# A two-layer transformer block on eight cores: exponentials over pairs of heads in the last steps, and the value product placed inside the next step's scores

## What was changed

In every step the value product moves to the middle of the next step's score blocks, where it followed the last of them. From step 21 of 32, when all maxima blocks have been issued, the score blocks come in pairs of heads: a pair fills two neighbouring banks (0 and 1, or 2 and 3), and one exponential of 128x1024 takes it out. `LEAD` goes from 3 to 4, so that four more maxima blocks are made ahead of the first step and the rows of each later group's maxima are ready a step earlier. The transposes of the first 128 features, their copy and their remainder move from behind the last step to the third step of the last group, and the late expert's gate and up products take banks 4 and 5 in place of 3 and 4.

```diff
--- before.py
+++ after.py
@@ -1218,7 +1218,7 @@
 HU = HG * QT * 2
 HM = HU // 2
 PER_STEP = HU // STEPS
-LEAD = 3
+LEAD = 4
 ROWS = 6 * HD
 
 SLOTS = ((0, 0), (1, 0), (2, 0), (0, 1), (1, 1), (0, 2))
@@ -1237,6 +1237,10 @@
 ORDER1 = list(range(CX, CX + SHARED)) + list(range(CX)) + list(range(CX + SHARED, C1))
 EARLY = SHARED + CX
 FILLS = (5, 6, 7, 8)
+PAIR = 2
+PAIRED = (NHG - 1) * STEPS - LEAD + 1
+SINGLE_BANKS = 3
+FEATURES_AT = 2
 GU_RING, DN_RING = 2, 3
 QKV_ORDER = [slice(n * D, (n + 1) * D) for n in (1, 2, 0)]
 
@@ -1322,7 +1326,7 @@
 
     def banks(i):
 
-        return ((2, 3), (0, 1))[i % 2] if i < EARLY else (3, 4)
+        return ((2, 3), (0, 1))[i % 2] if i < EARLY else (4, 5)
 
     def max_bank(g, u):
         return 3 + (g * HU + u) % 3
@@ -1372,12 +1376,15 @@
         SPARE.append(("turn", g - 1))
         if g < NHG - 1:
             SPARE.append(("maxima", g + 1))
+    SPARE.append(("features", 0))
     SPARE.append(("turn", NHG - 1))
     number = {task: n for n, task in enumerate(SPARE)}
 
     def tasks_at(hg, s):
         if s == 0 and hg:
             yield "turn", hg - 1
+        if s == FEATURES_AT and hg == NHG - 1:
+            yield "features", 0
         if s == STEPS - LEAD and hg < NHG - 1:
             yield "maxima", hg + 1
 
@@ -1386,6 +1393,27 @@
         ahead, u = divmod(PER_STEP * (s + LEAD), HU)
         g = hg + 1 + ahead
         return [(g, u + i) for i in range(PER_STEP)] if g < NHG else []
+
+    last_single = {n % SINGLE_BANKS: n + 1 for n in range(HG * PAIRED - SINGLE_BANKS, HG * PAIRED)}
+    single_left = {b: max(last_single.get(b, 0), last_single.get(b + 1, 0)) for b in (0, PAIR)}
+    pair_banks = sorted(single_left, key=single_left.get)
+
+    def blocks_at(t):
+
+        return HG if t < PAIRED else PAIR
+
+    def blocks_to(t, j):
+
+        return HG * min(t, PAIRED) + PAIR * max(t - PAIRED, 0) + j
+
+    def score_place(t, j):
+
+        if t < PAIRED:
+            n = HG * t + j
+            return j, 1, n % SINGLE_BANKS, n - SINGLE_BANKS + 1
+        m = PAIR * (t - PAIRED) + j
+        bank = pair_banks[m % 2]
+        return PAIR * j, PAIR, bank, HG * PAIRED + m - 1 if m >= 2 else single_left[bank]
 
     @block.sync
     def _(sp):
@@ -1647,10 +1675,14 @@
                 pe.wait_ge(qk_in[hg], 2 * len(SLOTS) * 16)
                 pe.wait_ge(ones_ok, hg + 1)
                 pe.wait_ge(m_in, (hg + 1) * 16)
-            n = (hg * STEPS + s) * HG + j
-            wait(pe, exp_ok, n - 2)
-            pe.matmul(ps[:, n % 3, :], k_stack[hg][0:ROWS + PART, j, s * P:(s + 1) * P],
-                      q_stack[hg][0:ROWS + PART, j, :], start=True, stop=True).then_inc(scores_ps, 1)
+            head, heads, bank, left = score_place(hg * STEPS + s, j)
+            wait(pe, exp_ok, left)
+            if (hg * STEPS + s, j) == (PAIRED, 0):
+                wait(pe, reduced, (NHG - 1) * HU - SECOND_AHEAD)
+            for n in range(heads):
+                ins = pe.matmul(ps[:, bank + n, :], k_stack[hg][0:ROWS + PART, head + n, s * P:(s + 1) * P],
+                                q_stack[hg][0:ROWS + PART, head + n, :], start=True, stop=True)
+            ins.then_inc(scores_ps, 1)
 
         def max_block(g, u):
             j, qt, kh = unit(u)
@@ -1664,7 +1696,7 @@
             t = hg * STEPS + s
             if s == 0:
                 wait(pe, o_out, hg)
-            pe.wait_ge(exp_ok, HG * (t + 1))
+            pe.wait_ge(exp_ok, blocks_to(t + 1, 0))
             for j in range(HG):
                 h = hg * HG + j
                 ins = pe.matmul(o_ps[32 * j:32 * j + VW, :], v_sb[:, s, h, :], probs[:, s % 2, j, :],
@@ -1677,6 +1709,9 @@
                 pe.wait_ge(o_out, arg + 1)
                 for t in range(QT):
                     ins = pe.transpose(spare[:, t * P:(t + 1) * P], o_sb[:, t * P:(t + 1) * P], ident[:])
+            elif task == "features":
+                attention_features(arg)
+                return
             else:
                 pe.wait_ge(split_ok, arg + 1)
                 ins = turned_maxima(spare)
@@ -1686,10 +1721,13 @@
 
             for t in range(QT):
                 ins = pe.transpose(ps[:, 7 - k, t * P:(t + 1) * P], att[:, t, k * P:(k + 1) * P], ident[:])
-            ins.then_inc(feature_ps, 1)
+            ins.then_inc(spare_ps if k == 0 else feature_ps, 1)
 
         def project(o, k):
-            pe.wait_ge(feature_lo, k + 1)
+            if k:
+                pe.wait_ge(feature_lo, 1)
+            else:
+                pe.wait_ge(spare_done, number["features", 0] + 1)
             for j in (2 * o, 2 * o + 1):
                 t, dst = slice(j * P, (j + 1) * P), acc(EARLY, j)
                 pe.matmul(dst, at_hi[:, k, t], wo_hi[:, k, :], start=(j % 2 == 0 and k == 0), stop=False,
@@ -1765,26 +1803,26 @@
         for hg in range(NHG):
             for s in range(STEPS):
                 units = max_units(hg, s)
-                for j in range(HG):
+                blocks = blocks_at(hg * STEPS + s + 1)
+                for j in range(blocks):
                     if s < STEPS - 1:
                         score_block(hg, s + 1, j)
                     elif hg < NHG - 1:
                         score_block(hg + 1, 0, j)
+                    if j == blocks // 2 - 1:
+                        weighted_values(hg, s)
                     if units:
                         max_block(*units[j])
-                weighted_values(hg, s)
                 for task, arg in tasks_at(hg, s):
                     spare_task(task, arg)
                 if hg == NHG - 1 and s < 2 * KD:
 
                     wait(pe, w_lo_ok, C1)
-                    wait(pe, reduced, (NHG - 1) * HU - SECOND_AHEAD)
                     gate_or_up(EARLY, s // KD, s % KD)
 
         spare_task("turn", NHG - 1)
         pe.wait_ge(turn_done, 1)
-        for k in range(KD):
-            attention_features(k)
+        attention_features(1)
         pe.wait_ge(wo_lo_ok, 1)
         for o in range(QT // 2):
             project(o, 0)
@@ -1840,10 +1878,11 @@
 
         def exponentials(hg, s):
             t = hg * STEPS + s
-            for j in range(HG):
-                act.wait_ge(scores_ps, HG * t + j + 1)
+            for j in range(blocks_at(t)):
+                head, heads, bank, _ = score_place(t, j)
+                act.wait_ge(scores_ps, blocks_to(t, j) + 1)
                 wait(act, pv_ok, t - 1)
-                act.activation(probs[:, s % 2, j, :], ps[:, (HG * t + j) % 3, :], ACT.Exp,
+                act.activation(probs[:, s % 2, head:head + heads, :], ps[:, bank:bank + heads, :], ACT.Exp,
                                scale=1.0 / HD ** 0.5).then_inc(exp_ok, 1)
 
         def take_out(hg):
@@ -1914,13 +1953,14 @@
                 exponentials(hg, s)
                 if s == 0 and hg:
                     take_out(hg - 1)
+                if s == FEATURES_AT + 1 and hg == NHG - 1:
+                    act.wait_ge(spare_ps, number["features", 0] + 1)
+                    act.activation(at_hi[:, 0, :], spare, ACT.Copy).then_inc(feature_hi, 1)
                 if s == STEPS - LEAD + 1 and hg < NHG - 1:
                     maxima_out(hg + 1)
         take_out(NHG - 1)
         silu_of(EARLY)
         act.wait_ge(feature_ps, 1)
-        act.activation(at_hi[:, 0, :], ps[:, 7, :], ACT.Copy).then_inc(feature_hi, 1)
-        act.wait_ge(feature_ps, 2)
         act.activation(at_hi[:, 1, :], ps[:, 6, :], ACT.Copy).then_inc(feature_hi, 1)
         hidden_high(EARLY)
 
@@ -2052,6 +2092,10 @@
             dve.tensor_tensor(dst.rearrange("p t (j d) -> p t j d", j=HG), src[:, :, :, 0:HD],
                               inv[:].rearrange("p t (j o) -> p t j o", o=1).broadcast_to([P, QT, HG, HD]),
                               ALU.mult).then_inc(turn_done if g == NHG - 1 else spare_done, 1)
+
+        def feature_rest(k, done):
+            dve.wait_ge(feature_hi, k + 1)
+            dve.tensor_tensor(at_lo[:, k, :], ps[:, 7 - k, :], at_hi[:, k, :], ALU.subtract).then_inc(done, 1)
 
         def add_experts(sem_out, bank_of, each=None):
             for h in range(TT // 2):
@@ -2138,11 +2182,11 @@
                 for task, arg in tasks_at(hg, s):
                     if task == "turn":
                         normalise_outputs(arg)
+                    elif task == "features":
+                        feature_rest(arg, spare_done)
         normalise_outputs(NHG - 1)
         product(EARLY)
-        for k in range(KD):
-            dve.wait_ge(feature_hi, k + 1)
-            dve.tensor_tensor(at_lo[:, k, :], ps[:, 7 - k, :], at_hi[:, k, :], ALU.subtract).then_inc(feature_lo, 1)
+        feature_rest(1, feature_lo)
         f = features(EARLY)
         dve.wait_ge(hid_hi_ok, C1)
         dve.tensor_tensor(hid_lo[f, EARLY % 2, :], hid[f, EARLY % 2, :], hid_hi[f, EARLY % 2, :],
```

## What the kernel has to compute

```python
qkv = jnp.einsum('bsd,ed->bse', x, w_qkv) + b_qkv
q, k, v = ...                                    # 16 heads of 16
scores = jnp.einsum('bhqd,bhkd->bhqk', q, k) / math.sqrt(HEAD_DIM)
probs = jax.nn.softmax(scores, axis=-1)
out = jnp.einsum('bhqk,bhkd->bhqd', probs, v)
return jnp.einsum('bsd,ed->bse', out, w_o) + b_o
```

## Where the time went without the edit

| what | us |
|---|---|
| measured, median of 3 runs (354.3 to 355.15) | 354.79 |
| the profiled execution's own time | 354.31 |
| its span, core 0 | 352.6 |
| TensorE busy | 309.5 |
| VectorE busy | 253.3 |
| ScalarE busy | 197.1 |
| value products of the 32 steps: first start to last start | 249.1 to 338.2 |
| from 255 us on: TensorE idle ahead of score blocks until the load of the maxima's rows landed | 0.7 |
| busy of 22 us from 268 us: TensorE / VectorE / ScalarE | 22.0 / 19.21 / 16.55 |

### Profiler output for the unedited kernel

How to read it: one execution, slowest core, us unless ns; L and a number is a source line. 1 busy time by engine, 2 the same in 40 slices (tenths; PEclk the granted TensorE clock), 3 DMA queues, 4 the chain that set the end, 5 groups by cost and what they waited for, 6 DMA issues and landing times.

```text
span 352.6 us, 5430 instructions; the slowest of 8 cores (350.2 to 352.6 us)
## 1 busy us (share of the span) xinstructions
PE 309.5 (88%) x1943; PEld 188.0 (53%) x1943; DVE 253.3 (72%) x398; ACT 197.1 (56%) x350; POOL 145.5 (41%) x142
## 2 busy tenths in 40 slices
PE   2297999999789997879878999998999999988966
PEld 0033466667458886768666787775232333222226
DVE  2666889999998798674857777876988888810032
ACT  3299985432544237476743334334878777777770
POOL 0252226754778993136557899862010010010000
PEclk9999999999969999998989999999999999999998
DMA  5999700000069000185599900000000000000001
GB/s 111 195 135 201 172 0 2 2 0 2 0 140 263 9 1 2 24 209 170 155 186 164 164 4 0 0 2 1 3 1 1 2 2 3 0 1 2 0 1 61
DMA packets 21334, 21.08 MB, mean 60 GB/s; under 512 B 3498, under 2 KB 18362, under 8 KB 21306
## 3 DMA queue, kind: packets, MB, share of 16 engines
q1 hardware_dynamic: 20874, 20.14, 25.9%
q0 software_dynamic: 432, 0.58, 1.9%
HBM read 18.36 MB, written 3.47 MB: 62 GB/s over the span
## 4 chain that ended last, share of the span: by engine, by line
PE 43%; DVE 9%; ACT 3%; issue 2%; DMA 1%; ACTq 0%; DVEq 0%
PE ps L1670 9%; PE ps L1652 8%; PE ps L1660 5%; PE ps L54 3%; PE ps L55 3%; PE ps L56 3%; PE ps L1582 2%; PE ps L1627 2%; PE ps L1629 2%; PE ps L1631 2%; ACT parts L1846 2%; DVE half_max L1952 1%; PE ps L1679 1%; DVE x_sb L1947 1%; DMA q_stack<-m_rows 1%
## 5 line engine op out<-in xcount | busy, mean ns | idle before, releaser
L1846 ACT ACTIVATE parts<-ps 128x512 f32<-128x512 f32 x128 | 65.8, 601 | 23.2 <-PE ps L1652 23.2
L2042 DVE TENSOR_REDUCE half_max<-ps 128x1 f32<-128x512 f32 x90 | 56.0, 682 | 8.2 <-PE ps L1660 8.0
L1652 PE MATMUL ps<-q_stack,k_stack 99*128 99x512 bf16 x128 | 45.3, 382 | 4.5 <-ACT parts L1846 3.2
L522 PE MATMUL ps<-mask,table 128*32 128x512 bf16 (+1 forms) x432 | 28.8, 387 | 11.5 <-DVE mask L965 11.3
L1952 DVE TENSOR_REDUCE half_max<-ps 128x1 f32<-128x512 f32 x38 | 26.1, 687 | 12.1 <-PE ps L1582 12.1
L1670 PE MATMUL ps<-parts,v_sb 128*32 128x512 f32 x256 | 34.1, 605 | 0.1
L1660 PE MATMUL ps<-k_stack,q_stack 96*128 96x512 bf16 x90 | 33.7, 380 | 0.4 <-DVE half_max L2042 0.4
L1652 PEld LDWEIGHTS ps<-q_stack,k_stack 99*128 99x128 bf16 x128 | 11.7, 97 | 39.1 <-ACT parts L1846 24.7
L965 DVE TENSOR_SCALAR mask<-region,entry 128x2048 bf16<-128x2048 bf16 (+1 forms) x36 | 26.8, 771 | 5.2 <-ACT region L760 4.4
L54 PE MATMUL ps<-xt_hi 128*128 128x512 f32 (+2 forms) x56 | 28.1, 502 | 1.1 <-DVE qkv L1973 1.1
L1489 POOL TENSOR_TENSOR m_parts<-neg_max,zeros 128x16 bf16<-128x16 f32 x4 | 0.9, 221 | 63.6 <-DVE neg_max L2038 63.6
(11 more groups left out here) (258 smaller groups left out, 808.6 us busy)
## 6 DMA issues: line engine op xcount, KB each, us to landing
k_stack<-k_parts SPq DMA_DIRECT2D x24, 128.0 KB, 4.5
k_parts<-parts SPq DMA_DIRECT2D x4, 384.0 KB, 2.7
q_stack<-q_parts SPq DMA_DIRECT2D x24, 64.0 KB, 4.6
region<-in_gate_w SPq DMA_DIRECT2D x2, 704.0 KB, 7.2
region<-in_up_w SPq DMA_DIRECT2D x2, 704.0 KB, 8.7
dn<-in_down_w SPq DMA_DIRECT2D x1, 1408.0 KB, 8.6
region<-in_idx SPq DMA_DIRECT2D x8, 128.0 KB, 6.0
x_sb<-in_x SPq DMA_DIRECT2D x2, 512.0 KB, 7.8
```

What stands on the lines that cost most here:

```text
L522: ins = pe.matmul(ps[b * LUT_ROWS:(b + 1) * LUT_ROWS, i % LOOK_BANKS, 0:cols], table[:, g, r, :], mask[:, n % MASKS, b, 0:cols], start=(g ...
L1652: pe.matmul(ps[:, n % 3, :], k_stack[hg][0:ROWS + PART, j, s * P:(s + 1) * P], q_stack[hg][0:ROWS + PART, j, :], start=True, stop=True).th ...
L1846: act.activation(probs[:, s % 2, j, :], ps[:, (HG * t + j) % 3, :], ACT.Exp, scale=1.0 / HD ** 0.5).then_inc(exp_ok, 1)
L2042: dve.tensor_reduce(half_max[:, g % 2, u:u + 1], ps[:, max_bank(g, u), :], AX.X, ALU.max, negate=True).then_inc(reduced, 1)
```

## Measured

New time over old: 1.0084, so slower.

The changed kernel took 357.87 us (median of 4 runs, 356.43 to 358.12) against 354.55 us of the kernel before: a ratio of 1.0084, 95% interval 1.0052 to 1.0116. It is slower by 3.3 us where 2.1 us less was forecast, and the time lies outside the range. All ratios are of means, and with their intervals they leave out the executions in which the cores of one die ran at a lower granted clock and over 1% longer than those of the other, or which took over 1.5% more than the fastest of their kernel; the medians count all.

A forecast was written before the change was run, and what follows sets the result against it. TensorE's instruction order was taken to set the pace in steps with maxima, a closed chain in steps with pairs. The terms 1.5 - 2.0 - 0.9 + 0.9 - 1.6 gave -2.1 us, so 352.7 us, range 350.3 to 355.5.

The forecast's parts named there:

- Steps with maxima: Attention steps with maxima: value product in the middle saves about 0.1 us in each of 20 steps, 2.0 in all.
- Waits for the maxima's rows: Attention steps with maxima: the larger lead takes away the waits for the maxima's rows, about 0.9 us saved.
- More maxima ahead of the first step: Ahead of the first step: four more maxima blocks, at VectorE's pace, cost 1.5 us.
- Steps in pairs: From step 21 on: closed chain of 2.7 us, worse in plain steps, better in gate-and-up steps; 0.9 us lost.
- Behind the last step: After the last step: half the feature transposes gone, first projection follows at once; 1.6 us saved, more if clock stays up.
- The way to the other side: Middle placement saves nothing with maxima (VectorE's reductions), pairs' chain costs 1 us more: 355.7 us; slower by over 0.2%: chance 0.14.

## Review

### Why the prediction was wrong

Steps are counted from 0 and run from one value product's start to the next one's.

**The main cause.** The change makes the kernel slower because the value product of a step was moved ahead of half of the next step's score blocks in TensorE's order. TensorE works in order, so whatever stands behind the value product cannot be issued while that product waits for ScalarE: it now idles 6.0 us ahead of value products, where it idled 0.1. With the placement undone, and all else of the change kept, the kernel took 361.8 us where the kernel before took 366.5 us on the same chip: 0.9884 times, and the whole change had 1.0084 on one chip and 1.0109 on another. The placement alone, put on the kernel before, cost 0.9%; part of that is a fall of the clock behind the last value product. Pairs with the product in the middle give a stretch from value product 20 to the end of the last one of 32.2 us, single blocks with it in the middle also 32.2; with it last they give 27.4 and 30.7 (30.8 before).

**Steps with maxima: forecast 2.0 us saved, measured nothing.** This is the step that failed: that the middle placement would save 0.1 us in each of 20 steps, and would uncover no other wait in them. The prediction took the period of 2.85 us for a floor of 2.75 plus a wait of 0.1 that could be saved. The floor is 2.85: seven starts 0.22 us apart, 0.31 from the last block to the value product, 0.99 from there to the next block. The 0.31 stays wherever the product stands, behind a maxima block before and behind a score block after. All plain steps are 2.85 us before and after, and also with the product last and the lead of 4 (at clock 1.00). The starts in the trace of before could tell this. The busy share alone could not: TensorE was busy for 22.0 of 22 us there, but a block counts as busy for 0.38 us with the next start 0.22 behind it, so a wait of 0.1 us would not show.

**Waits for the maxima's rows: forecast 0.9 us saved, measured gone but replaced.** These were waits of score blocks for the load of the rows that hold the next group's maxima. No block waits for that load any more. But the same steps lost the cover that the old order gave to other waits. The value product behind the copy of the outputs used to have a whole step's eight blocks ahead of it and has now three, which adds 0.4 us in steps 7 and 15. The transposes of the maxima used to follow 1 us of value product and now wait for GpSimd: steps 4 and 12 take 3.5 us. With the lead of 4 kept and the product put back last, steps 4 to 8 and 12 to 16 take 15.0 us each, against 15.7 and 15.8 in the changed kernel and 15.2 and 15.3 before, so this loss is the placement's and the lead itself saves a little. At the passage to pairs nothing stands between the last maxima block and a pair that needs the reductions done, and TensorE idles 1.2 us; with the product last that step (19) takes 2.38 us instead of 3.98. In sum the stretch from the first maxima block behind the experts' last full chunk to value product 20 grew by 2.8 us, where the prediction's terms for it came to 1.4 saved.

**More maxima ahead of the first step: forecast 1.5 us, measured 0.6.** The first score block is 1.9 us later. The first value product is only 0.6 us later, since three blocks of the next step stand ahead of it now and not eight. The other blocks are not saved but made behind it. So the price of the four maxima blocks, 1.9 us ahead of the first score block, was put too low at 1.5, and the smaller 0.6 comes from the new order, which the forecast did not count here.

**Steps in pairs: forecast 0.9 us lost, measured 1.1.** The mechanism was right: value product 1.0, pair 0.65, exponential 1.02, 0.05 for the semaphore give 2.72 us, forecast 2.7, and the last value product comes 2.72 us after the one before it and not 1.15. Two of the four gate and up steps hide their work in the chain (2.72 us), the other two take 3.12. That the sum came so close is in part luck. By its own step lengths, with 2.40 us for each plain step, the forecast adds up to 1.1 and not 0.9. The gate and up steps gave back 1.5 us and not 2.0, and steps 21 to 23 cost 0.4 and not 0.9, since they took 8.25 us before and not three times 2.40. The step from 20 to 21 was left out of it and adds 0.3. What the prediction didn't ask was what the same pairs would do with the product last: 2.0 to 2.2 us. The width was priced well: one exponential of 128x1024 took 1.02 us, two back to back 1.94. The Trainium skill, page ScalarE: Activation LUTs, section What ACT_TABLE_LOAD costs, gives 186 ns and 0.833 ns for each element for an operation with immediate scale and bias, by which 1024 elements are estimated at 1.04 us; the trace agrees with its 1.02.

**Behind the last step: forecast 1.6 us saved, measured 0.9 to 1.5 on half of the cores and nothing on the others.** The projection starts 1.7 us sooner, and four cores take 10.7 to 11.4 us from the last value product to the end, where the best of before took 12.3. On the other four the granted clock fell to 0.5, which is 1.2 GHz, for 6.8 us; before, it fell for 3.4 us on four of eight. Busy time and granted clock of core 7 ahead of and in the fall,

```profile
core 7: us, PE busy (x), PEclk, DMA share, GB/s
336.00:343.40 7.40, 4.74 (x31) 1.00 0.00 0
343.50:350.30 6.80, 5.99 (x28) 0.50 0.00 0
```

and of core 0, where it didn't fall:

```profile
334.40:341.80 7.40, 4.70 (x30) 1.00 0.00 0
341.90:348.70 6.80, 5.77 (x44) 1.00 0.00 0
```

Ahead of it TensorE was busy for 4.7 of 7.4 us on both, since it waits in every pair step and again behind the last. That share alone doesn't tell the two cores apart. With filler matmuls, whose results nobody reads, it was busy for 6.9 of 7.4 us, and no core of 16 fell. With the value product put back last and no filler it was busy for 5.9 of the same 7.4 us, and none of 8 cores fell. Before the change, on core 0, it was busy for 4.4 of the 7.4 us ahead of its shorter fall. So the fall goes along with the waits; why it hits some cores and not others stays open. The fall costs 2.4 to 3.1 us (13.1 to 13.8 against 10.7) on the cores that end last. The kernel's time is that of the slowest core, and the slowest core is one of those with the fall, so the saving does not show here. The Trainium skill, page TensorE: Matmul & The Clock Gate, part The HAM clock gate, says that idling halves the array's clock and activity restores it; the traces agree in kind, with gaps of 1.1 us at most ahead of the fall. That filler shortens the measured time is not shown: on one chip the changed kernel took 1.0109 times the kernel before and the one with filler 1.0072, and the intervals overlap.

**The sum.** Forecast for the attention up to the last value product: 0.5 us saved (1.5 - 2.0 - 0.9 + 0.9). Measured: 4.2 us lost (0.6 + 2.2 + 1.4), the same on all cores. Less 1.5 us behind it on undisturbed cores leaves 2.7 us lost where no clock falls; where it falls before and after, nothing is won behind it and 4.2 us are lost. The 3.3 us measured lie between. The way to the other side that the prediction named was that steps with maxima save nothing and the pairs cost 1 us more than summed, with 355.7 us. The first came, but not for the reason given, VectorE's reductions: in plain steps no block waits for them, and TensorE's own starts fill the 2.85 us. The pairs cost 0.5 us more and not 1. And it counted the saving as absent and not the uncovered waits.

### What to carry to other kernels

In an engine that works in order, an operation that waits for another engine belongs behind the work that doesn't need its result: here a block moved from ahead of the value product to behind it no longer covered its wait. Draw the chain through the consumer before widening a stage: wider exponentials brought 3.3 us with two pairs of blocks queued ahead of the product and no gain that showed with one. Work out a period's floor from the distances between starts, the passage from one kind of operation to the next included (0.31 us here, where blocks of one kind start 0.22 apart). A saving at the very end of a kernel counts only on the core that ends last.

### What was not expected of the hardware

- TensorE's granted clock fell to 0.5 behind a stretch in which no gap was longer than 1.1 us and 4.7 of 7.4 us were busy, on some cores of one execution and not on others that ran the same instructions at the same pace. It stayed down for 6.8 us, through 6.0 us of busy matmuls; their starts were 0.21 us apart, 0.12 at full clock.
- In the executions on the two later chips the granted clock stood at 0.81 for 148 to 161 us on 46 of 48 cores; in the first execution of the changed kernel it did so for 15 us at most. Four score blocks, four maxima blocks and a value product took 3.40 us at that clock instead of 2.85. The other two cores, 6 and 7 of the changed kernel's later execution, never went to 0.81 and kept 2.85 us, while cores 4 and 5 of the same die were at 0.81 for 153 and 156 us. So the chip alone does not set it, and its cause stays open. The Trainium skill, page TensorE: Matmul & The Clock Gate, part The HAM clock gate, tells of a current limiter that takes a whole die to 13/16. The traces show that level, but not for all cores of a die at once.
